# Dispatch of a mixture of experts: slots of the second choice split between two engines, late places from shifted edges, one weight split later

### Which function is being tuned?

```python
logits = xt @ wg                                   # (2048, 8)
topv, topi = jax.lax.top_k(softmax(logits), 2)
masks = one_hot(topi.T, 8)
flat = masks.reshape(2 * N, 8)
locs = jnp.cumsum(flat, axis=0) - 1
pos = jnp.sum(locs * flat, axis=-1).reshape(2, N).T
valid = pos < 512
gate = topv / topv.sum(-1, keepdims=True) * valid
disp = zeros((8, 512, 256)).at[topi, where(valid, pos, 0)].add(xt * valid)
h = relu(einsum('ecm,emh->ech', disp, w1) + b1)
y = einsum('ech,ehm->ecm', h, w2) + b2
out = x + sum(gate[..., None] * y[topi, pos], axis=1)
```

### Which lines change?

The second choice's `in_slot` tiles of the early rows are made by ScalarE as a difference (place minus number), 14 operations, and one VectorE comparison with 0 over all 14; the first choice's stay 14 VectorE comparisons. Early numbers are worked out before the last batch's values are normalised, not after. The late rows' place within a group is found by a conversion to integer and a bitwise and, and their group by comparing the position with the group's edges, shifted per row by its expert; the row-weighted late table input goes from ScalarE to VectorE, and the late gates go from the middle of VectorE's chain to its end. The rounding of w2 for expert 0 on ScalarE comes after the last rows are normalised, and the subtractions that give w2's low part on VectorE come after the first gathered rows are turned: one half after the gates are picked, the other inside expert 0, with TensorE's waits split to match. Declarations, constants' buffers and semaphores are left out here.

```diff
@@ -407,6 +417,9 @@
                 pool.iota(iota_k[:, :], [[0, TOPK], [P, TILES]], base=0, channel_multiplier=0, **exact).then_inc(const_tmp, 1)
                 pool.iota(iota_p[:, :], [[1, 1]], base=1, channel_multiplier=1, **exact).then_inc(const_tmp, 1)
+                pool.iota(iota_back[:, :], [[-1, P]], base=P - 1, channel_multiplier=0, **exact).then_inc(const_tmp, 1)
+                pool.iota(edges[:, 0, :], [[FAR, EXPERTS], [P, CAP // P + 1]], base=-1, channel_multiplier=0, **exact).then_inc(const_tmp, 1)
+                pool.iota(edges[:, 1, :], [[FAR, EXPERTS], [-P, CAP // P + 1]], base=CAP - 1, channel_multiplier=0, **exact).then_inc(const_tmp, 1)
                 pool.wait_ge(const_tmp, 8)
@@ -445,7 +458,7 @@

             def late_tiles():
-                pool.wait_ge(late_eq_ready, 1)
+                pool.wait_ge(late_eq_ready, 2)
                 tiles = iota_k[:, :].rearrange("p (k t) -> p k t", k=TOPK)[:, :, EARLY:].unsqueeze(3).broadcast_to([P, TOPK, 2, SLOTS])
@@ -531,8 +544,8 @@
                     last_powers(0)
                     last_powers(1)
+                    late_tiles()
                     late_gate()
-                    late_tiles()
                 elif out_part(s):
@@ -566,7 +579,7 @@
             routing_constants()
             steps(step)
-            pool.wait_ge(const_tmp, 15)
+            pool.wait_ge(const_tmp, 18)

@@ -703,10 +716,11 @@
                                scale=rs2[:, 0, t:t + 1]).then_inc(x2n_ready, 1)

-            def late_rows():
-                act.wait_ge(late_eq_ready, 1)
-                act.activation(late_in_tile[0][:, :, :, :].rearrange("p k t g -> p k (t g)"), eq[:, :, EARLY:, :].rearrange("p k t g -> p k (t g)"),
-                               ACT.Copy, scale=iota_p[:, 0:1]).then_inc(late_in_tile_ready, 1)
+            def slot_differences(lo, hi):
+                if lo == 0:
+                    act.wait_ge(spart_ready, 1)
+                for t in range(lo, hi):
+                    act.activation(in_slot[:, 1, t, :], iota_s[:, :], ACT.Identity, bias=spart[:, 1, t:t + 1], scale=-1.0).then_inc(differences_ready, 1)

@@ -761,13 +775,15 @@
                     prefetch(3)
                 elif s == B:
+                    slot_differences(0, 2)
                     round_attention(s)
+                    slot_differences(2, 8)
                     early_rows()
-                    first_weights(2, 4)
+                    slot_differences(8, EARLY)
                     normalise_last(0)
                     late_ratio()
                     normalise_last(1)
-                    late_rows()
+                    first_weights(2, 4)
                 elif 0 < s < B:
@@ -984,7 +1000,8 @@
                 chain[0] += 1
                 ins.then_inc(chained, 1)
-                early_slots(lo, hi)
+                if hi > lo:
+                    early_slots(lo, hi)
                 dve.wait_ge(chained, chain[0])
@@ -1054,29 +1071,42 @@
                 late_onehots()

+            def shift_edges():
+                for k in range(TOPK):
+                    dve.scalar_tensor_tensor(place_edges[:, k], expert_all[:, k, EARLY:].unsqueeze(2).broadcast_to([P, 2, EDGES]), -float(FAR),
+                                             edges[:, k, :].unsqueeze(1).broadcast_to([P, 2, EDGES]), ALU.mult, ALU.add).then_inc(edges_ready, 1)
+
             def late_places():
-                early_slots(8, 11)
+                shift_edges()
+                early_slots(8, 9)
                 dve.wait_ge(late_counted, 1)
                 then(dve.tensor_tensor(late_base[:, :, :, :].rearrange("p e k t -> p (e k t)"), late_count.rearrange("p n t -> p (n t)"),
-                                       late_onehot[:, :, :, :].rearrange("p e k t -> p (e k t)"), ALU.mult), 11, 13)
-                then(dve.tensor_reduce(late_pos[:, :, :].rearrange("p k t -> p (k t)"), late_base[:, :, :, :].rearrange("p e k t -> p (k t) e"), AX_X, ALU.add), 13, 15)
-                then(dve.tensor_scalar(late_pos[:, 1, :], late_pos[:, 1, :], -1.0, float(CAP - 1), ALU.mult, ALU.add), 15, 17)
-                then(dve.tensor_scalar(late_c3[:, :, :], late_pos[:, :, :], float(P), None, ALU.is_ge), 17, 19)
-                for n in range(2, CAP // P):
-                    then(dve.scalar_tensor_tensor(late_c3[:, :, :], late_pos[:, :, :], float(n * P), late_c3[:, :, :], ALU.is_ge, ALU.add), 15 + 2 * n, 17 + 2 * n)
+                                       late_onehot[:, :, :, :].rearrange("p e k t -> p (e k t)"), ALU.mult), 9, 10)
+                then(dve.tensor_reduce(late_pos[:, :, :].rearrange("p k t -> p (k t)"), late_base[:, :, :, :].rearrange("p e k t -> p (k t) e"), AX_X, ALU.add), 10, 11)
+                dve.wait_ge(edges_ready, 2)
+                dve.tensor_copy(late_whole[:, :, :], late_pos[:, :, :]).then_inc(late_spart_ready, 1)
+                then(dve.tensor_tensor(within[:, :, :, :], place_edges[:, :, :, :], late_pos[:, :, :].unsqueeze(3).broadcast_to([P, TOPK, 2, EDGES]),
+                                       ALU.is_ge), 11, 12)
+                dve.wait_ge(late_spart_ready, 1)
+                dve.tensor_scalar(late_part[:, :, :], late_whole[:, :, :], P - 1, None, ALU.bitwise_and).then_inc(late_spart_ready, 1)
+                lower, upper = (within[:, :, :, :].rearrange("p k t (e q) -> p (k t e) q", e=EXPERTS)[:, :, n:n + CAP // P] for n in range(2))
+                for k in range(TOPK):
+                    half_rows = slice(2 * EXPERTS * k, 2 * EXPERTS * (k + 1))
+                    dve.tensor_tensor(eq[:, k, EARLY:, :].rearrange("p t (e q) -> p (t e) q", e=EXPERTS), lower[:, half_rows], upper[:, half_rows],
+                                      ALU.not_equal).then_inc(late_eq_ready, 1)
+                dve.wait_ge(late_spart_ready, 2)
+                dve.tensor_copy(late_spart[:, :, :], late_part[:, :, :]).then_inc(late_spart_ready, 1)
+                early_slots(12, 14)
+                dve.wait_ge(late_spart_ready, 3)
+                for k, numbers in enumerate((iota_s, iota_back)):
+                    for t in range(2):
+                        last = dve.tensor_scalar(in_slot[:, k, EARLY + t, :], numbers[:, :], late_spart[:, k, t:t + 1], None, ALU.is_equal)
+                last.then_inc(late_in_slot_ready, 1)
+                dve.wait_ge(late_eq_ready, 2)
+                dve.tensor_scalar(late_in_tile[0][:, :, :, :], eq[:, :, EARLY:, :], iota_p[:, 0:1], None, ALU.mult).then_inc(late_in_tile_ready, 1)
                 dve.wait_ge(late_ratio_ready, 2)
-                then(dve.tensor_scalar(den[:, EARLY:], ratio[:, EARLY:], 1.0, None, ALU.add), 23, 25)
+                then(dve.tensor_scalar(den[:, EARLY:], ratio[:, EARLY:], 1.0, None, ALU.add))
                 dve.reciprocal(gates[:, EARLY:, 0], den[:, EARLY:]).then_inc(late_gates_ready, 1)
-                then(dve.scalar_tensor_tensor(late_grp[:, :, :], expert_all[:, :, EARLY:], float(CAP // P), late_c3[:, :, :], ALU.mult, ALU.add), 25, 28)
-                dve.scalar_tensor_tensor(late_spart[:, :, :], late_c3[:, :, :], -float(P), late_pos[:, :, :], ALU.mult, ALU.add).then_inc(chained, 1)
-                chain[0] += 1
-                dve.tensor_tensor(eq[:, :, EARLY:, :], late_grp[:, :, :].unsqueeze(3).broadcast_to([P, TOPK, 2, SLOTS]),
-                                  iota_g[:, :].unsqueeze(1).unsqueeze(1).broadcast_to([P, TOPK, 2, SLOTS]), ALU.is_equal).then_inc(late_eq_ready, 1)
-                dve.wait_ge(chained, chain[0])
-                for k in range(TOPK):
-                    for t in range(2):
-                        last = dve.tensor_scalar(in_slot[:, k, EARLY + t, :], iota_s[:, :], late_spart[:, k, t:t + 1], None, ALU.is_equal)
-                last.then_inc(late_in_slot_ready, 1)

@@ -1107,7 +1137,7 @@
                 for n in range(2, CAP // P):
                     then(dve.scalar_tensor_tensor(c3[:, :, :], pos[:, :, :], float(n * P), c3[:, :, :], ALU.is_ge, ALU.add))
-                then(dve.scalar_tensor_tensor(spart[:, :, :], c3[:, :, :], -float(P), pos[:, :, :], ALU.mult, ALU.add))
+                dve.scalar_tensor_tensor(spart[:, :, :], c3[:, :, :], -float(P), pos[:, :, :], ALU.mult, ALU.add).then_inc(spart_ready, 1)
                 then(dve.scalar_tensor_tensor(grp[:, :, :], expert_all[:, :, 0:EARLY], float(CAP // P), c3[:, :, :], ALU.mult, ALU.add))
@@ -1116,9 +1146,15 @@
             def early_slots(lo, hi):

-                for n in range(lo, hi):
-                    k, t = divmod(n, EARLY)
-                    dve.tensor_scalar(in_slot[:, k, t, :], iota_s[:, :], spart[:, k, t:t + 1], None, ALU.is_equal).then_inc(in_slot_ready, 1)
+                if lo == 0 and hi > 0:
+                    dve.wait_ge(spart_ready, 1)
+                for t in range(lo, hi):
+                    dve.tensor_scalar(in_slot[:, 0, t, :], iota_s[:, :], spart[:, 0, t:t + 1], None, ALU.is_equal).then_inc(in_slot_ready, 1)
+
+            def equal_slots():
```

(48 more changed lines are left out.)

### What does the profiler show before the change?

The page is one execution under the profiler, slowest core; times in us unless marked ns, Lnnn a source line. Parts: engine busy times, 40 slices in busy tenths (PEclk is TensorE's granted clock), DMA queues, the critical chain, the costliest instruction groups (busy, mean ns, idle before and its releaser), DMA issues.

```text
span 406.9 us, 8246 instructions
## 1 busy us (share of the span) xinstructions
PE 360.7 (89%) x3027; PEld 312.7 (77%) x3049; DVE 293.0 (72%) x660; ACT 189.5 (47%) x264; POOL 213.8 (53%) x308
## 2 busy tenths in 40 slices
PE   3786889999999999996229999999999999999993
PEld 3765577888888887684217898989898999989893
DVE  6686877778787777868834787776778777776851
ACT  4433557565657566566215244263634336263320
POOL 8569867676768472444374018072543708160434
PEclk9999999999999999998558999999999999999999
DMA  8875715253524246125337019092553809140224
GB/s 213 226 198 181 212 39 142 95 136 103 143 67 126 86 129 198 54 105 173 63 81 282 2 24 283 20 259 65 178 142 99 226 13 281 34 53 10 26 30 48
DMA packets 38380, 49.30 MB, mean 121 GB/s; under 512 B 7169, under 2 KB 34212, under 8 KB 37316
## 3 DMA queue, kind: packets, MB, share of 16 engines
q1 hardware_dynamic: 29652, 34.93, 29.0%
q0 software_dynamic: 6192, 8.46, 10.9%
q10 hardware_dynamic: 2496, 5.38, 4.1%
HBM read 27.73 MB, written 8.41 MB: 89 GB/s over the span
## 4 chain that ended last, share of the span: by engine, by line
PE 75%; DVE 10%; DMA 5%; issue 3%; POOL 2%; ACT 2%; SPq 1%; ACTq 0%; another core or an unknown queue 0%; DVEq 0%; POOLq 0%
PE ps L2056 22%; PE ps L2068 19%; PE ps L1470 5%; PE ps L1295 4%; DVE nm L920 4%; PE ps L1319 3%; PE ps L1356 3%; PE ps L2079 3%; PE ps L1382 2%; PE ps L1521 2%; PE ps L1481 2%; DMA w_hi<-nmT 2%; PE ps L1298 2%; PE ps L2039 2%; PE ps L1323 2%
## 5 line engine op out<-in xcount | busy, mean ns | idle before, releaser
L1896 POOL DMA_INDIRECT out_dram<-Y,scatter_idx x32 | 51.3, 1604 | 105.9 <-DVE Y L2020 90.4
L1938 ACT ACTIVATE hr<-ps,b_sb 128x512 f32<-128x512 f32 x64 | 43.2, 686 | 99.4 <-PE ps L2056 63.5
L920 DVE TENSOR_REDUCE nm<-ps 128x2 f32<-128x512 f32 (+1 forms) x96 | 62.6, 682 | 14.9 <-PE ps L1298 13.9
L2068 PE MATMUL ps<-w_hi,h_hi 128*128 128x256 f32 x224 | 63.2, 282 | 0.0
L2068 PE MATMUL ps<-w_lo,h_hi 128*128 128x256 f32 x224 | 62.5, 279 | 0.0
L2068 PE MATMUL ps<-w_hi,h_lo 128*128 128x256 f32 x224 | 62.5, 279 | 0.0
L1995 DVE CAST h_hi<-hr 128x512 fp32r<-128x512 f32 x60 | 27.4, 456 | 39.1 <-ACT hr L1938 39.0
L2056 PE MATMUL ps<-XT_hi,w_hi 128*128 128x512 f32 x128 | 51.3, 401 | 1.9 <-DVE XT_lo L2026 1.9
L2056 PE MATMUL ps<-XT_lo,w_hi 128*128 128x512 f32 x128 | 50.9, 398 | 0.0
L2056 PE MATMUL ps<-XT_hi,w_lo 128*128 128x512 f32 x128 | 50.9, 397 | 0.0
L2068 PEld LDWEIGHTS ps<-w_hi,h_lo 128*128 128x128 f32 x224 | 42.1, 188 | 1.5
(11 more groups left out here) (278 smaller groups left out, 892.7 us busy)
## 6 DMA issues: line engine op xcount, KB each, us to landing
raw<-in_L_ffn_w_dram SPq DMA_DIRECT2D x12, 1024.0 KB, 8.1
raw<-in_L_ffn_w_dram ACTq DMA_DIRECT2D x4, 1024.0 KB, 6.1
c_sb<-in_ctx_dram SPq DMA_DIRECT2D x8, 256.0 KB, 3.1
out_dram<-x_all SPq DMA_DIRECT2D x8, 256.0 KB, 3.6
xn_rows<-x2n SPq DMA_DIRECT2D x7, 256.0 KB, 3.3
x_all<-in_x_dram SPq DMA_DIRECT2D x1, 1280.0 KB, 6.6
w_lo<-k_h SPq DMA_DIRECT2D x9, 128.0 KB, 3.1
w_hi<-q_h SPq DMA_DIRECT2D x9, 128.0 KB, 2.6
```

The lines of the kernel that those rows point to most:

```text
L920: dve.tensor_reduce(nm[:, tile, h:h + count], max_bank[u % 2].rearrange("p (h j) -> p h j", h=count), AX_X, ALU.max, negate=True).then_inc ...
L1896: pool.indirect_dma_start(out_rows[:, :], bass.IndirectOffsetOnAxis(ap=scatter_idx[:, ST * e + j:ST * e + j + 1], axis=0), Y[q][:, j, :], ...
L1938: act.activation(hr[c % 2][:, :], h_bank[c % 4], ACT.Relu, bias=b1_sb[q][:, c:c + 1]).then_inc(hr_ready, 1)
L2068: last = pe.matmul(y_bank[j // 2][:, (j % 2) * D:(j % 2 + 1) * D], a[c % 4][:, j * P:(j + 1) * P], w[q][:, c, :], start=(c == 0 and n == 0 ...
```

### How long did it take before?

| what | value |
|---|---|
| time, median of 3 | 407.52 us (407.11 to 408.3) |
| profiled execution's own time | 408.68 us |
| its span | 406.9 us |
| mean granted TensorE clock | 0.964 |
| TensorE busy | 360.7 us (89%) |
| VectorE busy | 293.0 us (72%) |
| ScalarE busy | 189.5 us (47%) |
| GpSimd busy | 213.8 us (53%) |

### What was expected?

The prediction took a serial path of VectorE's dispatch chain, GpSimd's gathers and the turned rows as the bound, with TensorE full afterwards. Its terms, 0.7 + 1.2 = 1.9 us less, gave 405.7 us, range 404.5 to 407.1.

### What happened to the run time?

New time over old: 0.9962, so close to no change.

The changed kernel took 406.64 us (median of 20 runs, 405.5 to 410.03), the kernel before 408.59 us in 20 runs beside it. The medians lie 1.95 us apart. The ratio is 0.9962 with a 95% interval of 0.9944 to 0.9979: faster by 0.38%, which is 1.55 us of 408.59, between 0.9 and 2.3 us by the interval. Ratios here are estimated from fast runs alone and are not the quotient of the medians beside them. The profiled execution took 406.63 us and spans 404.9 us; that of before spans 406.9 us.

The account below looks back on a forecast made before the run.

Parts of the forecast that it names:

- The earlier start: Serial path before expert 0: the first gather would start about 203.0 us instead of 203.69, a gain of 0.7 us.
- the gather would wait for the late gates' store: Before the first gather: late gates leave GpSimd about 200.4 us, their store lands near 202, so most gain goes uncollected.
- 1.7 was forecast: End of the late chain before the first gather: the table could be read about 1.7 us earlier.
- the last rows would come 1.2 us earlier: VectorE's dispatch: two early tiles instead of six (1.81 us) ahead bring last rows and logits about 1.2 us earlier.
- the late chain would save 0.5 us: Behind the last rows: single comparisons go, wide comparison, edges and row-weighted table input come in; perhaps 0.5 us left.
- The comparison over all 14 tiles: Wide comparison behind ScalarE's differences, estimated at 0.9 to 1.3 us.
- all 14 single comparisons: Chain behind the last rows: 14 single comparisons taken away, at about 0.16 us each.
- moving w2's subtractions would be what shortens the first gather, by 1.2 us: First gather beside two w2 subtractions (2.35 us): moving them takes it from 2.12 to near 0.95 us, 1.2 less.
- a long first gather by first use: Rival at the first gather: first use makes it long; with slow comparison and later gates, about 408.0 us; slower 0.03.

### Why the prediction came out, and where its steps missed

The prediction was 405.7 us for a kernel at 407.52, from a gain of 1.9 us: 0.7 from an earlier first gather and 1.2 from a shorter one. The changed kernel took 406.64 us against 408.59 (ratio 0.9962, 0.9944 to 0.9979, a gain of 1.55 us), so direction and size held, but the reasons given for both parts held only in part.

**The main cause.** Two pieces of the serial path between the last batch and expert 0 got shorter. From the split of the last batch's attention into high and low parts on VectorE to the first gather the path went from 14.87 to 14.18 us, 0.69 less; from there to expert 0's first matmul from 9.47 (a second trace of the kernel before) to 8.49 us, 0.98 less, because the first gather took 1.08 us instead of 2.12: it no longer starts at the head of a VectorE subtraction that holds it. Their sum is 1.67 us. It reaches the end, since TensorE is busy for 90% or more of every slice from there to the last but one.

**The earlier start, 0.7 us predicted, 0.69 measured.** The forecast said that the gather would wait for the late gates' store and so collect little of VectorE's gain. That held: the table was written 1.74 us earlier relative to the split (1.7 was forecast), but the gather waited for the store. With the gates' two operations moved ahead of the late slots the gather started 0.62 us earlier still. That both numbers agree so closely is luck: the gates come at the end of the same VectorE chain, and two terms of that chain were wrong by about 0.7 us each, in opposite directions.

**A step that failed: the last rows would come 1.2 us earlier with two early tiles ahead of them instead of six.** They came 0.66 us earlier (3.75 us after the split instead of 4.41). The forecast shared the 1.81 us of the six tiles evenly. They are not even: the first took 1.00 us, and each of the five behind it added 0.16, so that four fewer save 0.65. The first stayed, and stayed as long: in both kernels it runs beside a GpSimd operation on the early tiles and ends 0.05 us after it. With both tiles placed behind the first tile of the last rows, six tiles took 1.05 us, and the gather came 0.75 us earlier than in the changed kernel. The Trainium skill, page "SBUF — State Buffer", section "Who interferes with whom", says that VectorE and GpSimd share a pair of ports, that a two-port operation of VectorE contends for it, and that the second to issue waits for the first. The long first tile fits such a wait: 1.00 us where a free one takes 0.24, with its end 0.05 us behind GpSimd's. That the tile is a two-port operation, or that GpSimd was first, no run shows: the records start the two within 0.01 us of each other.

**A term that was mis-sized the other way: the late chain would save 0.5 us.** It saved 1.2: from the late one-hot to the writing of the table it is 201.57 - 196.47 = 5.10 us against 202.69 - 196.38 = 6.31. The comparison over all 14 tiles took 0.62 us, where 0.9 to 1.3 was estimated. The forecast also counted all 14 single comparisons as gone behind the rows, though four of them were the ones it had already counted ahead of the rows; behind the late one-hot there were 20 before and are 8 now, 12 fewer. The two misses nearly cancelled: the late one-hot came 0.53 us earlier, and with 1.21 from the chain that makes the 1.74.

**The other step that failed: moving w2's subtractions would be what shortens the first gather, by 1.2 us.** The gather did get 1.04 us shorter, to 1.08 us and not the 0.95 forecast. That the subtractions held it in the kernel before is shown: moved alone, in the kernel before, they left a gather of 1.08 us. But in the changed kernel the move was not needed. With the subtractions put back it took 405.91 us (ratio 0.9938, 0.9914 to 0.9962) and its first gather 1.08 us: the store of the gates had already pushed the gather to within 0.09 us of the first subtraction's end, and the second, recorded as starting when the gather did, did not hold it. Only with the gates early and the subtractions back did the gather start 0.06 us into the first one, and it took 2.12 us again. So the late gates, which cost 0.6 us, and the moved subtractions each keep the gather out of the way, and here either is enough; for the late gates that is luck of timing, by the 0.09 us of one trace. The same section of that page of the Trainium skill says that an operation of VectorE with two inputs in SBUF contends with a GpSimd instruction that reads SBUF, and that the shared pair is an exclusive lock. The trace agrees, with the gather ending 0.96 us after the first subtraction's end.

**The rival named, a long first gather by first use, fell:** the first gather was 1.08 us in five kernels that also issue it first.

What stays open: what the subtractions' move is worth alone in time. Its ratio is 0.9989 (0.9966 to 1.0012), and one trace in which TensorE's clock rose 5.9 us after expert 0's first matmul, instead of 3.2, does not settle it. Nor do the times rank the kernel with the gates early (0.9945, 0.992 to 0.9969), the one with the two tiles behind (0.9952, 0.9925 to 0.998) and the one with the gates early and the subtractions back (0.9978, 0.9939 to 1.0017) against the changed one; when they start the gather, and how long it takes, is read from one trace each.

### What carries over to other kernels?

Do not share a group's time evenly before looking at its single operations: of six equal tiles one took 1.00 us beside GpSimd's work and five added 0.16 each, so that removing four saved 0.65 us and not 1.2. Here a GpSimd gather was long or short by the operation of VectorE that was running when it started, so a part of a change that looks necessary can be made idle by another part that moves the start; undo each part by itself before crediting it. When a chain is shortened, list everything that the next stage waits for: here the store of two small columns took back about 1 us of the 1.74 us won.

### What did the runs show of the hardware that was not expected?

- A gather that starts 0.06 us into a 1.22 us subtraction takes 2.12 us and ends while a second subtraction still runs; one that starts 0.09 us before such a subtraction's end, with another behind it, takes 1.08. The hold ends with the operation that was running.
- Small operations of GpSimd are held too. Its two for the last rows took 0.61 and 0.54 us in the changed kernel, against 0.24 each in the kernel before. The first lies beside the wide comparison and ends 0.09 us after it, the second beside the shift of the edges and ends about 0.08 us after that.

```profile
196.64 0.61 POOL L445 TENSOR_SCALAR ve<-mv 128x1 f32<-128x1 f32 x1 [0.79 <-DVE mv L1036]
197.33 0.54 POOL L446 TENSOR_SCALAR ve<-mv 128x1 f32<-128x1 f32 x1
```

```profile
196.54 0.62 DVE L1157 TENSOR_SCALAR in_slot<-in_slot 128x1792 bf16<-128x1792 bf16 x1
197.41 0.39 DVE L1076 SCALAR_TENSOR_TENSOR place_edges<-expert_all,edges 128x80 f32<-128x80 f32 x2
```

- It goes the other way round too: a VectorE tile that takes 0.24 us alone took 1.00 beside a GpSimd operation of 0.94 us, in both kernels.
- TensorE's granted clock, 0.50 in the dispatch (1.2 GHz), came back to 1.00 (2.4 GHz) 2.8 to 5.9 us after expert 0's first matmul in the eight traces, in the middle of matmuls that follow without a gap, and the stretch from that matmul to the end goes with it: 192.4 us where it came back first, 193.8 where last.
